# Two adjacency tiles on ScalarE's queue, weights and biases as one late tensor, a longer warm-up

**Profiler page.** The page is one execution under the profiler, slowest core; times in us unless marked ns, Lnnn a source line. Parts: engine busy times, 40 slices in busy tenths (PEclk is TensorE's granted clock), DMA queues, the critical chain, the costliest instruction groups (busy, mean ns, idle before and its releaser), DMA issues.

```text
span 167.5 us, 1904 instructions; the slowest of 8 cores (163.9 to 167.5 us)
## 1 busy us (share of the span) xinstructions
PE 158.4 (95%) x703; PEld 128.8 (77%) x703; DVE 132.8 (79%) x129; ACT 133.3 (80%) x121; POOL 1.6 (1%) x9
## 2 busy tenths in 40 slices
PE   7399999999999999999999999999999999999970
PEld 2168888888888888888888888888888888888850
DVE  1489998799778999989797977898777979982344
ACT  5256999999988989899898988889888099995020
POOL 3000000000000000000000000000000000000000
PEclk9957999999999999999999999999999999999997
DMA  6999999999989889897998576677676525300002
GB/s 133 220 320 344 342 365 297 254 295 339 284 323 309 284 247 344 280 274 266 286 288 286 204 264 245 235 254 250 237 243 250 184 94 184 129 0 0 0 0 72
DMA packets 7979, 38.62 MB, mean 231 GB/s; under 512 B 928, under 2 KB 1824, under 8 KB 4512
## 3 DMA queue, kind: packets, MB, share of 16 engines
q1 hardware_dynamic: 7760, 38.21, 71.2%
q10 hardware_dynamic: 144, 0.26, 0.5%
q0 software_dynamic: 64, 0.00, 0.0%
HBM read 37.95 MB, written 0.52 MB: 230 GB/s over the span
## 4 chain that ended last, share of the span: by engine, by line
PE 92%; DMA 4%; DVE 1%; issue 1%; POOL 1%; DVEq 0%; ACT 0%; POOLq 0%
PE mask_ps L561 18%; PE edge_ps L572 18%; PE mask_ps L562 18%; PE edge_ps L573 18%; PE edge_ps L574 18%; DMA bias_row<-b_edge 4%; PE edge_out_ps L580 1%; PE node_out_ps L580 1%; PE node_out_ps L601 1%; PE mask_ps L580 0%; DVE normed L479 0%; POOL bias_row L331 0%; DVE summed L460 0%; ACT rest_support L360 0%; DVE stats L464 0%
## 5 line engine op out<-in xcount | busy, mean ns | idle before, releaser
L425 DVE TENSOR_TENSOR adj_lo<-raw,adj_hi 128x2048 fp32r<-128x2048 f32 (+2 forms) x39 | 74.2, 1902 | 2.0 <-ACT adj_hi L353 1.9
L353 ACT ACTIVATE adj_hi<-raw 128x2048 fp32r<-128x2048 f32 (+2 forms) x39 | 62.4, 1604 | 13.8 <-PE edge_ps L574 7.8
L344 ACT ACTIVATE relu_out<-raw 128x2048 bf16<-128x2048 f32 x32 | 60.6, 1894 | 0.0
L418 DVE TENSOR_SCALAR mask<-raw 128x2048 fp32r<-128x2048 f32 (+2 forms) x39 | 40.3, 1033 | 18.2 <-PE mask_ps L562 15.6
L572 PE MATMUL edge_ps<-adj_hi,x_hi 128*128 128x512 f32 (+1 forms) x132 | 51.4, 389 | 0.0
L573 PE MATMUL edge_ps<-adj_lo,x_hi 128*128 128x512 f32 (+1 forms) x132 | 51.2, 388 | 0.0
L574 PE MATMUL edge_ps<-adj_hi,x_lo 128*128 128x512 f32 (+1 forms) x132 | 51.0, 386 | 0.0
L561 PE MATMUL mask_ps<-mask,x_hi 128*128 128x512 f32 x128 | 50.8, 397 | 0.0
L562 PE MATMUL mask_ps<-mask,x_lo 128*128 128x512 f32 x128 | 50.5, 395 | 0.0
L573 PEld LDWEIGHTS edge_ps<-adj_lo,x_hi 128*128 128x128 f32 x132 | 25.2, 191 | 5.0
L572 PEld LDWEIGHTS edge_ps<-adj_hi,x_hi 128*128 128x128 f32 x132 | 25.2, 191 | 5.0
(11 more groups left out here) (38 smaller groups left out, 30.1 us busy)
## 6 DMA issues: line engine op xcount, KB each, us to landing
raw<-adj SPq DMA_DIRECT2D x27, 1024.0 KB, 6.7
raw<-adj SPq DMA_DIRECT2D x8, 512.0 KB, 11.7
x_stage<-x SPq DMA_DIRECT2D x7, 512.0 KB, 8.5
raw<-adj SPq DMA_DIRECT2D x3, 256.0 KB, 6.3
raw<-adj ACTq DMA_DIRECT2D x1, 256.0 KB, 2.9
x_own<-x SPq DMA_DIRECT2D x1, 256.0 KB, 10.1
out<-normed SPq DMA_DIRECT2D x1, 256.0 KB, 2.1
out<-normed SPq DMA_DIRECT2D x2, 128.0 KB, 1.8
```

Source lines behind the costliest of these rows:

```text
L344: act.activation(relu_out[:, g % 2], raw[:, g % RAW_RING], ACT.Relu, scale=NEG_SCALE, accum_out=neg_sums[:, g:g + 1]).then_inc(negatives_a ...
L353: act.activation(adj_hi[:, g % SPLIT_RING, span], raw[:, g % RAW_RING, span], ACT.Copy).then_inc(hi_ready, 1)
L418: dve.tensor_scalar(mask[:, g % MASK_RING, span], raw[:, g % RAW_RING, span], 0.0, None, ALU.is_gt).then_inc(mask_ready, 1)
L425: dve.tensor_tensor(adj_lo[:, g % SPLIT_RING, span], raw[:, g % RAW_RING, span], adj_hi[:, g % SPLIT_RING, span].bitcast(F32), ALU.subtrac ...
```

**Old kernel.**

- time, median of 3 runs: 168.73 us (168.56 to 169.12)
- the profiled execution's own time: 169.26 us
- its span, slowest core (core 6): 167.5 us
- spans of cores 0 to 7: 167.3, 164.8, 165.2, 165.7, 166.3, 163.9, 167.5, 166.8 us
- mean granted TensorE clock, cores 0 to 7: 0.972, 0.980, 0.987, 0.980, 0.979, 0.997, 0.973, 0.992
- busy on core 6: TensorE, VectorE, ScalarE: 158.4 (95%), 132.8 (79%), 133.3 us (80%)

**Task.**

```python
pos = (adj > 0).astype(x.dtype)
neg = (adj < 0).astype(x.dtype)
node_support = jnp.concatenate([pos @ x, neg @ x], axis=1)
node_output = node_support @ node_weight + node_bias
edge_output = (adj @ x) @ edge_weight + edge_bias
y = x + jax.nn.relu(node_output) + edge_output
out = (y - y.mean(-1)) / jnp.sqrt(y.var(-1) + 1e-5)
```

**Patch.** ScalarE's queue issues the first two tiles instead of one. The host packs weights and biases, the biases repeated over 128 partitions, into one tensor of 128 x 640, and one transfer of 320 KB behind unit 5 replaces two of weights there and two of bias rows at the start. The bias matmul, its ones row and the copy from PSUM go. The warm-up has 14 matmuls instead of 11, and the second unit comes in four pieces instead of two.

```diff
--- before.py
+++ after.py
@@ -40,9 +40,10 @@
 EPS = 1e-5
 NEG_SCALE = -(2.0 ** 64)
 MIXED = 6
-HEAD = [4, 2, 2, 2, 2]
+HEAD = [4, 4, 2, 2, 2]
 NEG_LAG = 2
-WARM_UP = 11
+WARM_UP = 14
+ACT_PIECES = 2
 X_PIECES = [P, 3 * P, 4 * P] + [8 * P] * 7
 
 
@@ -62,9 +63,9 @@
 BIAS_AT = 12
 
 
-def adj_resnorm(nc, adj, x, w_node, b_node, w_edge, b_edge, out):
+def adj_resnorm(nc, adj, x, params, out):
     BLOCKS, UNITS = adj.shape[0], adj.shape[1]
-    F = w_edge.shape[0]
+    F = P
     SUBS = COLS // P
     ALL = BLOCKS * UNITS
     OWN = BLOCKS * COLS // P * F
@@ -128,11 +129,7 @@
         mask_support = sbuf("mask_support", [P, COLS], F32)
         edge_support = sbuf("edge_support", [P, COLS], F32)
         rest_support = sbuf("rest_support", [P, COLS], F32)
-        w_node_sb = sbuf("w_node_sb", [P, 2, F], F32)
-        w_edge_sb = sbuf("w_edge_sb", [P, F], F32)
-        bias_row = sbuf("bias_row", [1, 2 * F], F32)
-        ones_row = sbuf("ones_row", [1, P], F32)
-        bias_sb = sbuf("bias_sb", [P, 2 * F], F32)
+        params_sb = sbuf("params_sb", [P, 5, F], F32)
         eps_sb = sbuf("eps_sb", [P, 1], F32)
         summed = sbuf("summed", [P, SUBS, F], F32)
         normed = sbuf("normed", [P, SUBS, F], F32)
@@ -147,10 +144,8 @@
         node_out_ps = [psum(f"node_out_ps_{b}", [P, SUBS, F], F32) for b in range(BLOCKS)]
         edge_out_ps = [psum(f"edge_out_ps_{b}", [P, SUBS, F], F32) for b in range(BLOCKS)]
 
-        w_pos_sb, w_neg_sb = w_node_sb[:, 0], w_node_sb[:, 1]
-        b_node_sb, b_edge_sb = bias_sb[:, 0:F], bias_sb[:, F:2 * F]
-
-        bias_ps = node_out_ps[0][:].rearrange("p s f -> p (s f)")[:, 0:2 * F]
+        w_pos_sb, w_neg_sb, w_edge_sb, b_node_sb, b_edge_sb = (params_sb[:, n] for n in range(5))
+
         total_ps = mask_ps[0][0:1, 0:1]
         rest_ps = edge_ps[0]
         rest_out_ps = mask_ps[LAST][:].rearrange("p (s f) -> p s f", f=F)
@@ -161,10 +156,7 @@
         raw_loaded = [semaphore(f"raw_loaded_{slot}") for slot in range(RAW_RING)]
         x_head_loaded = [semaphore(f"x_head_loaded_{i}") for i in range(X_HEAD)]
         x_loaded = [semaphore(f"x_loaded_{slot}") for slot in range(X_RING)]
-        weights_loaded = semaphore("weights_loaded")
-        biases_loaded = semaphore("biases_loaded")
-        bias_spread = semaphore("bias_spread")
-        bias_copied = semaphore("bias_copied")
+        params_loaded = semaphore("params_loaded")
         constants_set = semaphore("constants_set")
         warm_set = semaphore("warm_set")
         x_hi_ready = semaphore("x_hi_ready")
@@ -275,19 +267,17 @@
 
             def load_in_pieces(g):
                 for i, (t0, t1) in enumerate(pieces(g)):
-                    if (g, i) == (0, 0):
-                        continue
                     if g == 0:
                         for n in x_due(0, i):
                             load_x(n)
+                    if g == 0 and i < ACT_PIECES:
+                        continue
                     sp.dma_start(raw[:, g, cols(t0, t1)], adj_source(g, i)).then_inc(head_loaded[piece(g, i) - 1], 16)
 
             def store(b, s0, s1, nth):
                 sp.wait_ge(normed_ready, nth)
                 sp.dma_start(out[b, :, s0 * F:s1 * F], normed[:, s0:s1].rearrange("p s f -> p (s f)")).then_inc(stored, 16)
 
-            for n in x_due(0, 0):
-                load_x(n)
             for g in range(ALL):
                 if g > 0:
                     for n in range(x_needed(g - 1, TILES), x_needed(g, TILES)):
@@ -298,8 +288,7 @@
                     load_unit(g)
                 if g == RAW_RING:
 
-                    sp.dma_start(w_node_sb[:], w_node.rearrange("(k p) f -> p k f", p=P)).then_inc(weights_loaded, 16)
-                    sp.dma_start(w_edge_sb[:], w_edge).then_inc(weights_loaded, 16)
+                    sp.dma_start(params_sb[:].rearrange("p n f -> p (n f)"), params).then_inc(params_loaded, 16)
                 if g == FIRST_DONE + STORE_AT:
                     store(*rounds[0], 1)
             for n in range(1, len(rounds)):
@@ -327,9 +316,6 @@
         def _(pool):
             pool.memset(eps_sb[:], EPS).then_inc(constants_set, 1)
             pool.memset(ones[:], 1.0).then_inc(constants_set, 1)
-            pool.memset(ones_row[:], 1.0).then_inc(constants_set, 1)
-            pool.dma_start(bias_row[:, 0:F], b_node.unsqueeze(0)).then_inc(biases_loaded, 16)
-            pool.dma_start(bias_row[:, F:2 * F], b_edge.unsqueeze(0)).then_inc(biases_loaded, 16)
 
         @block.scalar
         def _(act):
@@ -364,8 +350,9 @@
                 act.activation(std[:, s0:s1], mean_var[:, s0:s1, 1], ACT.Sqrt, bias=eps_sb[:]).then_inc(std_ready, 1)
 
 
-            act.dma_start(raw[:, 0, cols(*pieces(0)[0])], adj_source(0, 0)).then_inc(head_loaded[0], 16)
-            act.wait_ge(constants_set, 3)
+            for i in range(ACT_PIECES):
+                act.dma_start(raw[:, 0, cols(*pieces(0)[i])], adj_source(0, i)).then_inc(head_loaded[i], 16)
+            act.wait_ge(constants_set, 2)
             act.activation(std[:, 0:1], eps_sb[:], ACT.Sqrt)
             for g in range(ALL):
                 if g == FIRST_DONE + EVICT_AT:
@@ -427,9 +414,7 @@
 
             def bias_x():
 
-                dve.wait_ge(bias_spread, 1)
-                dve.tensor_copy(bias_sb[:], bias_ps).then_inc(bias_copied, 1)
-                dve.wait_ge(bias_copied, 1)
+                dve.wait_ge(params_loaded, 16)
                 dve.wait_ge(x_lo_ready, X_HEAD)
                 rows = x_own[:].rearrange("p (s f) -> p s f", f=F)
                 dve.tensor_tensor(rows, rows, b_edge_sb.unsqueeze(1).broadcast_to([P, BLOCKS * SUBS, F]),
@@ -586,19 +571,16 @@
 
             def project_edge(b):
                 pe.wait_ge(edge_evicted, b + 1)
-                project(edge_out_ps[b], edge_support, w_edge_sb[:]).then_inc(edge_projected, 1)
+                project(edge_out_ps[b], edge_support, w_edge_sb).then_inc(edge_projected, 1)
 
             def project_rest():
                 pe.wait_ge(rest_evicted, 1)
-                project(rest_out_ps, rest_support, w_edge_sb[:], HALF, SUBS).then_inc(rest_projected, 1)
+                project(rest_out_ps, rest_support, w_edge_sb, HALF, SUBS).then_inc(rest_projected, 1)
 
 
             pe.wait_ge(warm_set, 1)
             for _ in range(WARM_UP):
                 pe.matmul(mask_ps[LAST][:], warm[:, 0:P], warm[:], start=True, stop=True)
-            pe.wait_ge(constants_set, 3)
-            pe.wait_ge(biases_loaded, 2 * 16)
-            pe.matmul(bias_ps, ones_row[:], bias_row[:], start=True, stop=True).then_inc(bias_spread, 1)
             for g in range(ALL):
                 b, u = order[g]
                 for i, (t0, t1) in enumerate(pieces(g)):
@@ -615,11 +597,10 @@
                         times_adj(edge_ps[b], g, t0, t1, first=(u, t0) == (0, 0),
                                   last=(b, u, t1) == (0, UNITS - 1, TILES)).then_inc(split_used, 1)
                 if g == FIRST_DONE + PROJECT_AT:
-                    pe.wait_ge(weights_loaded, 2 * 16)
-
-                    pe.wait_ge(bias_copied, 1)
+                    pe.wait_ge(params_loaded, 16)
                     project_node(0)
                     project_edge(0)
+            pe.wait_ge(constants_set, 2)
             pe.wait_ge(summed_up, 1)
             pe.matmul(total_ps, neg_total[:], ones[:], start=True, stop=True).then_inc(total_ready, 1)
             project_node(LAST)
@@ -658,6 +639,10 @@
     N, F = x.shape
     own = N // CORES
     blocks, units = own // COLS, N // (TILES * P)
+
+    params = np.concatenate([
+        np.asarray(L0_gnn_node_weight).reshape(2, P, F).transpose(1, 0, 2).reshape(P, 2 * F), L0_gnn_edge_weight,
+        np.broadcast_to(L0_gnn_node_bias, (P, F)), np.broadcast_to(L0_gnn_edge_bias, (P, F))], axis=1)
 
     inputs = []
     for core in range(CORES):
@@ -673,10 +658,7 @@
         inputs.append({
             "adj": packed,
             "x": np.concatenate([x_rows[:, c0:c1].reshape(-1) for c0, c1 in zip(ends[:-1], ends[1:])]),
-            "w_node": np.ascontiguousarray(L0_gnn_node_weight),
-            "b_node": np.ascontiguousarray(L0_gnn_node_bias),
-            "w_edge": np.ascontiguousarray(L0_gnn_edge_weight),
-            "b_edge": np.ascontiguousarray(L0_gnn_edge_bias),
+            "params": params,
         })
 
     nc = bacc.Bacc("TRN2", target_bir_lowering=False, num_devices=1)
```

**Forecast.** TensorE, busy 95% of the span, was taken to set the end. A kept clock worth 3.6 us to the slowest core, less 0.6 us for spread and lost clock, gave 3.0 us off: 165.7 us, range 164.4 to 167.3.

**Effect.** The kernel now needs 0.83% less time.

| | before | after |
|---|---|---|
| time, median of 20 runs each | 168.81 us | 167.32 us |
| time after over time before | | 0.9917, 95% interval 0.9893 to 0.9941 |
| profiled execution: its time, its slowest core's span | 169.26, 167.5 us | 166.71, 164.9 us |
| slowest core's span, median over the executions compared | 166.8 us (21 executions beside the first experiments) | 165.3 us (17 executions) |
| span of a core, mean over cores and executions | 165.1 us | 164.4 us |

The change makes the kernel 0.83% faster, about 1.4 us, where 3.0 us were forecast; the time lies just above the range, which ended at 167.3. Medians of times are taken over all runs, while ratios, intervals and spans leave out those in a slower state, in which cores ran longer at a lower granted clock: 3 of the 20 of after, whose other 17 have a median of 167.07 us.

A forecast was written before the change was run, and what follows sets the result against it.

The forecast's parts named there:

- This step of the forecast: TensorE at the start: with the bias matmul out, every core keeps the higher clock; worth 3.6 us to the slowest core.
- only short gaps would be left: TensorE behind the 14 warm-ups: first tile follows at about 6 us with only short gaps, so the clock stays up.
- an earlier start soon meets the arrivals: Third unit on core 5: remainder ends at 17.81 us, TensorE takes it at 17.98, so little more can be had.
- the size of the sum, 3.0 us: Whole kernel: 3.6 us for the slowest core's kept clock, less 0.6 us, gives 3.0 us off, to 165.7 us.
- 0.6 us for spread: Allowance taken off the 3.6 us, for spread over eight cores and a little lost clock.
- a help of some tenths: At the third unit's arrival: second tile on ScalarE's queue and quarter pieces help by some tenths of a us.
- The larger parameter load: Late load of parameters: with two extra issues on SyncE, against one saved, takes back some of the tenths gained.
- the risk named in the forecast: TensorE pauses between tiles, some core's clock falls, extra issues delay the third unit: about 169.4 us; chance of slower 0.05.

The follow-up runs named there:

- the bias part alone: Kernel before with weights and biases as one late tensor, no bias matmul, 11 warm-ups, second unit in two pieces, second tile on SyncE's queue: 166.89 us, ratio 0.9876.

**Why the direction was right and the size was twice too large.**

**The main cause.** The change gains because TensorE's clock no longer falls at the start. Before, TensorE ran out of warm-up at about 5.5 us and waited up to 2.5 us for a bias row; behind that pause the slowest core of the traced execution did 9 matmuls from 8.5 to 12 us at a granted clock of 0.50, and the same core 14 at 1.00 after the change. Seven of the eight cores did 9 to 12 there; only the one that had waited least, 0.57 us, did 17, and after the change all did 14 to 17. What is lost at the start comes out at the end: by 24 us the cores of before had done 54 to 71 matmuls of the product, and their spans, 167.5 to 163.9 us, stand in just that order. Longer warm-up alone (20 matmuls instead of 11, bias matmul and late start left in place) took 166.80 us, 0.9917 of the kernel before, which is the ratio of the whole change (0.9917). This step of the forecast held in its outcome: with the bias matmul out, every core of the traced execution kept the clock. Its reason, that only short gaps would be left, did not: two cores still paused 1.3 and 1.8 us before the second tile, where waits of 1.3 and 1.4 us had cost two cores of before the clock. Why it stayed up is not shown, so that part was luck as far as is known.

**The early start brings nothing net.** The forecast said that an earlier start soon meets the arrivals. That held in part. The first tile came at 5.6 to 6.8 us, where about 6 was forecast (14 warm-ups at the mean pace of the 11, 4.30 us, would end at 6.7). With the first tile at 7.7 to 9.1 us and the clock kept, cores spanned 164.4 us on average, as in the changed kernel. But with the bias matmul out and the second tile left on SyncE's queue they spanned 163.8 to 163.9: the early start is worth about 0.5 us of a core's mean span, and the second tile on ScalarE's queue takes it back. With the early start and no warm-up at all, matmuls of the first tiles started 0.43 us apart and the kernel took 168.93 us, 1.0019 of the kernel before; about 1 us of that lies outside the spans and is not explained, and the slowest core's span, 166.1 us, was 1.0 us below that of before.

**The step that failed is the size of the sum, 3.0 us.** It was made of 3.6 us, the distance in one traced execution between the slowest core (167.5 us) and the one that had kept its clock (163.9 us), taken as what a kept clock is worth to the slowest core, less 0.6 us for spread. Longer warm-up alone, which kept the clock on every core traced, took the slowest core's span from 166.8 to 164.9 us, 1.9 us instead of 3.6; the whole change took it to 165.3, 1.5 us instead of 3.0. The sum was wrong at both ends.

First, the starting point. 167.5 us is a high sample: over 21 other executions the slowest core's span had a median of 166.8 us, over 17 more 167.1, over 16 more 166.9. This is 0.4 to 0.7 us that the medians never had to give: the traced execution had taken 169.26 us, and the 3.0 us were taken off a median of 168.73.

Second, the landing point. I took it that every core would come to 163.9 us and the slowest to 164.5. The slowest came to 165.3 us. The runs show two things that hold it up.

- The second tile on ScalarE's queue was booked as a help of some tenths. It costs some tenths itself. Its 256 KB share the stream with the second piece of x, which the same tile needs: that piece was rounded at 4.2 to 5.3 us before and at 6.0 to 7.2 us after, while the second tile itself was rounded at 6.3 to 7.7 us before and at 6.8 to 7.6 after. It was put ahead of a transfer that it has to wait for. With that tile back on SyncE's queue the mean span fell from 164.4 to 163.9 us and the slowest core's from 165.3 to 164.6; put on ScalarE's queue on top of the bias part alone, it took the ratio from 0.9876 to 0.9942, the mean span from 163.8 to 164.2 and the slowest core's from 165.0 to 165.5. The intervals of the ratios touch in both comparisons, so the direction is shown twice and the size, 0.4 to 0.7 us, only roughly. The Trainium skill, page "DMA: Bandwidth & Descriptors", section "Issuing engines are not separate DMA queues", says that transfers started by different engines run on the same 16 DMA engines and interleave, so that several issuing engines save only the time to issue. The trace agrees: on core 3 the piece of x took 6.0 us to land instead of 3.2, and the second tile, issued about 0.4 us earlier, took 6.2 us instead of 5.8 and landed no sooner.
- The rest goes with arrivals. On core 5 of the changed kernel the third unit's first half was rounded at 16.04 us, 0.6 us later than before (15.48), and TensorE was busy for 3.07 of the 4 us from 16 to 20; which core is hit changes from run to run, and the metric takes the worst. Without the second unit's transfer (its buffer set to ones), at equal work of TensorE, VectorE and ScalarE, the pauses behind 12 us went away and the slowest span fell to 163.6 us, the time to 165.37. That run does not part the two things cleanly, as the pause before the second tile went away on four of its eight cores. The 0.6 us allowed for spread over eight cores was too little: in the changed kernel the median core spans 164.3 us and the slowest 165.3.

The two add up: 0.4 to 0.7 us from the starting point and 0.8 us (165.3 less 164.5) from the landing point are 1.2 to 1.5 us, of the 1.6 us that were missing (3.0 less 1.4). The quarter pieces, booked with that tile as a help of some tenths, and the three extra warm-ups add no gain that these runs can show: with the second tile on SyncE's queue the kernel took 0.9881 of the kernel before with both and 0.9876 without. The larger parameter load was not tried alone. That the clock falls all the same on some core was the risk named in the forecast; it did not come true in the traced execution of the changed kernel. In 4 of the 17 executions counted a core spanned 166.0 us or more, and without a trace of them it stays open whether its clock fell; that would be a third thing behind the 165.3 us.

**What to carry to other kernels.**

Before moving work to start earlier, ask whether the engine waits for data or for its clock: filling a pause with more warm-up is one number to change, and here it bought as much as the whole rewrite. A second issuing queue reorders a full stream, so what goes on it must not overtake something that the same step needs. Where the metric is the worst of eight cores, take the distance to be gained from several executions, not from the slowest and the fastest core of one trace.

**What the runs showed of the hardware that was not expected.**

The granted clock in the record is not always the clock that the matmuls show. Without warm-up, core 5 had a recorded 1.00 from 8.5 to 12 us, with 8 matmuls in 3.5 us, 0.43 us from start to start; at 0.23 us apart it would be 15. The kernel before has such a core too: core 7, at 166.8 us one of its slow cores, has a recorded 1.00 and 9 matmuls in this window, as many as core 6 had at a recorded 0.50.

```profile
core 7: us, PE busy (x) PEld busy (x) DVE busy (x) ACT busy (x) POOL busy (x), PEclk, DMA share, GB/s
8.50:12.00 3.50, 3.50 (x9) 2.79 (x9) 2.65 (x6) 2.17 (x3) 0.00 (x0) 1.00 1.01 288
```

The Trainium skill, page "TensorE: Matmul & The Clock Gate", section "Seeing it yourself", warns that the recorded events of the clock can be unreliable; here they were, and the distance between starts is the better witness.

The length of a pause alone does not tell whether the clock falls. With the bias part and the second tile on ScalarE's queue, behind 11 warm-ups, one core lost the higher level behind a pause of 1.95 us between the first two tiles (0.43 us apart behind it), and another in the same execution kept it behind 2.28 us. Before the change, waits of 1.29 and 1.36 us for the bias row were enough on two cores; 1.80 us behind 14 warm-ups, in the changed kernel, was not.
